# Reordering the instruction streams of a software-pipelined RWKV-7 layer on five engines

### What is the reference?

```python
xx = jnp.pad(x, ((0, 0), (1, 0), (0, 0)))[:, :Tx] - x
lo = jnp.tanh((x + xx * time_maa_x) @ maa_w1.T)            # in 4 groups of 32
xrg, xwa, xk, xv = x[None] + xx[None] * (lo @ maa_w2 + time_maa)
r = xrg @ Wr.T;  k = xk @ Wk.T;  v = xv @ Wv.T
g = jnp.tanh(xrg @ gate_w1.T) @ gate_w2
# decay w, gates a, ma, mk: low-rank products of xwa, xk; kk: k + low rank, normalised per head
k = k * ma + k * a * (1.0 - ma);  k = k * jnp.exp(w * mk);  b = -kk * a
def step(s, inp):                                          # per head, along time
    sa = jnp.einsum('bhij,bhj->bhi', s, a_)
    s = s * w_[:, :, None, :] + sa[..., None] * b_[:, :, None, :] + v_[..., None] * k_[:, :, None, :]
    return (s, jnp.einsum('bhij,bhj->bhi', s, q_))
y = groupnorm(y) * ln_w + ln_b + (sum(r * k * time_faaaa) * v)
x = x + (y * g) @ Wo.T
x2 = layernorm(x); x_scale = amax(abs(x2)) / 127.0         # per row
x = x + round(x2 / x_scale) @ weight_q.T * x_scale * weight_scale + bias
```

### What does the change do?

The pieces and their instructions are the same. The order within `tile_step` is another one on GpSimd, ScalarE, VectorE and TensorE, as the diff shows hunk by hunk in that order. On ScalarE the low-rank tanh of the next tile and the table load move with it.

```diff
--- before.py
+++ after.py
@@ -484,25 +484,26 @@
 
             def tile_step(i, mix=True, project=True, solve=True, finish=True):
                 j, m, n = i + 1, i - 1, i - 2
+                if mix:
+                    norm_rstd(j)
                 if solve:
                     bonus(m)
+                    state_queries(m)
                     weighted_bonus(m)
-                    state_queries(m)
-                if mix:
-                    norm_rstd(j)
+                if project:
+                    kept_keys(i)
+                if finish:
+                    add_bonus(n)
                 if solve:
                     bonus_values(m)
                 if project:
-                    kept_keys(i)
-                if finish:
-                    add_bonus(n)
+                    undecayed(i)
+                if finish:
+                    residual_bias(n)
                     norm2_rstd(n)
-                if project:
-                    undecayed(i)
                 if mix:
                     mixed_inputs(j, XWA, XRG)
                 if finish:
-                    residual_bias(n)
                     finish_rows(n)
 
             constants()
@@ -699,63 +700,63 @@
                 j, m, n = i + 1, i - 1, i - 2
                 if solve:
                     removal_pairs(m)
+                if project:
+                    keys(i)
+                if solve:
+                    key_pairs(m)
                 if finish:
                     squared_heads(n)
-                if solve:
-                    key_pairs(m)
-                if project:
-                    keys(i)
+                if project:
+                    a_gate(i)
+                    ma_gate(i)
+                if solve:
+                    value_pairs(m)
+                if project:
+                    mk_gate(i)
+                    squares(i)
+                if solve:
+                    power(m, 0)
+                if project:
+                    decay_gate(i)
                 if finish:
                     tables(EXP_LN)
                     log_variance(n)
                     inverse_deviation(n)
                 if project:
+                    log_sigmoid(i)
+                if mix:
+                    normalised(j)
+                if solve:
+                    power(m, 1)
+                if finish:
+                    head_affine(n)
+                if solve:
+                    power(m, 2)
+                if project:
+                    log_squares(i)
+                if mix:
+                    front_transposed(j)
+                if project:
+                    queries(i)
+                    key_decay(i)
+                    exponentials(i)
+                    values(i)
+                if mix:
                     tables(SIGMOID_TANH)
-                    ma_gate(i)
-                    a_gate(i)
-                if solve:
-                    power(m, 0)
-                if project:
-                    squares(i)
-                    decay_gate(i)
-                if solve:
-                    value_pairs(m)
-                    power(m, 1)
-                if finish:
-                    head_affine(n)
-                if project:
-                    mk_gate(i)
-                    tables(EXP_LN)
-                    log_sigmoid(i)
-                if solve:
-                    power(m, 2)
-                if project:
-                    log_squares(i)
-                    queries(i)
-                    exponentials(i)
-                if mix:
-                    normalised(j)
-                    front_transposed(j)
-                if project:
-                    values(i)
+                    low_rank(j)
                 if solve:
                     solution(m, 0)
                 if project:
-                    key_decay(i)
-                    tables(SIGMOID_TANH)
                     gate_hidden(i)
-                if mix:
-                    low_rank(j)
                 if solve:
                     output_gate(m)
+                    outputs(m, 0)
+                if finish:
+                    quantised(n)
+                if solve:
                     solution(m, 1)
-                if finish:
-                    quantised(n)
                 if mix:
                     hidden(j, 0)
-                if solve:
-                    outputs(m, 0)
-                if mix:
                     hidden(j, 1)
                 if solve:
                     outputs(m, 1)
@@ -1003,71 +1004,69 @@
 
             def tile_step(i, mix=True, project=True, solve=True, finish=True):
                 j, m, n = i + 1, i - 1, i - 2
+                if mix:
+                    norm_input(j)
                 if solve:
                     token_major_values(m)
+                    scores_b(m)
                 if finish:
                     head_variance(n)
-                if solve:
-                    scores_b(m)
+                if project:
+                    removal_keys(i)
+                if solve:
                     scores_k(m)
-                if project:
-                    removal_keys(i)
-                if solve:
                     bonus_rows(m)
-                if mix:
-                    norm_input(j)
-                if solve:
                     power(m, 0)
                 if project:
                     key_norm(i)
-                if solve:
-                    bonus_sums(m)
+                if mix:
+                    norm_shift(j)
                 if finish:
                     head_norm(n)
+                if project:
+                    decay_sums(i)
                 if solve:
                     power(m, 1)
                     token_major_keys(m)
                 if project:
-                    decay_sums(i)
+                    key_decay(i)
                 if finish:
                     gate_heads(n)
                 if solve:
+                    bonus_sums(m)
+                    power(m, 2)
+                if mix:
+                    shift_mix(j)
+                if project:
+                    removal_directions(i)
+                if solve:
+                    half_inverse(m)
+                if finish:
+                    residual(n)
+                if solve:
+                    right_hand_sides(m, 0)
+                    inverse(m)
+                if project:
+                    decayed(i)
+                if finish:
+                    quantiser(n)
+                    quantised_rows(n)
+                if solve:
+                    update_state(m, 0)
+                if mix:
+                    mixed_inputs(j, XWA, XWA)
+                if solve:
+                    right_hand_sides(m, 1)
+                if mix:
+                    mixed_inputs(j, XK, XV)
+                if solve:
                     bonus(m)
-                    power(m, 2)
-                if project:
-                    removal_directions(i)
-                if mix:
-                    norm_shift(j)
-                if solve:
-                    half_inverse(m)
-                    right_hand_sides(m, 0)
-                if project:
-                    key_decay(i)
-                if solve:
-                    inverse(m)
-                if project:
-                    decayed(i)
-                if mix:
-                    shift_mix(j)
-                if finish:
-                    residual(n)
-                if solve:
-                    update_state(m, 0)
-                if finish:
-                    quantiser(n)
-                if solve:
-                    right_hand_sides(m, 1)
-                if finish:
-                    quantised_rows(n)
-                if mix:
-                    mixed_inputs(j, XWA, XWA)
-                    mixed_inputs(j, XK, XV)
+                if mix:
+                    mixed_inputs(j, XRG, XRG)
+                if solve:
+                    update_state(m, 1)
                 if project:
                     undecayed(i)
-                if mix:
-                    mixed_inputs(j, XRG, XRG)
-                if solve:
-                    update_state(m, 1)
                 if finish:
                     feed_forward(n)
 
@@ -1324,66 +1323,66 @@
                     keys(i, [2, 3])
                 if solve:
                     scores_b(m)
+                if project:
+                    gates(i)
+                if solve:
                     scores_k(m)
                 if project:
-                    gates(i)
+                    decay_gate(i)
                 if solve:
                     power(m, 0)
                 if project:
-                    decay_gate(i)
+                    values(i, [0])
+                    values(i, [1])
                     queries(i, [0])
-                    values(i, [0])
                 if solve:
                     power(m, 1)
                 if project:
                     queries(i, [1])
+                    values(i, [2])
```

(130 more changed lines are left out.)

### What did one profiled run look like?

The page is one execution under the profiler, slowest core; times in us unless marked ns, Lnnn a source line. Parts: engine busy times, 40 slices in busy tenths (PEclk is TensorE's granted clock), DMA queues, the critical chain, the costliest instruction groups (busy, mean ns, idle before and its releaser), DMA issues.

```text
span 3365.5 us, 175696 instructions
## 1 busy us (share of the span) xinstructions
PE 2931.0 (87%) x80128; PEld 2550.6 (76%) x80128; DVE 2887.9 (86%) x5699; ACT 1831.5 (54%) x3457; POOL 1444.6 (43%) x1224
## 2 busy tenths in 40 slices
PE   6898888998888989888888888888988889888895
PEld 5777777787777777777777777777777778777774
DVE  4888898898898888898888988888888889889885
ACT  3555564564554555655555645555556556555452
POOL 5344344444353444444443543534434435435332
PEclk8999999999999999999999999999999999999997
DMA  3121221221211212212212212122122122122121
GB/s 115 46 60 38 53 56 36 58 55 36 60 46 45 60 37 53 59 38 53 56 38 56 52 39 60 39 52 60 37 53 56 38 56 56 38 56 48 43 53 36
DMA packets 92604, 170.69 MB, mean 51 GB/s; under 512 B 13908, under 2 KB 14932, under 8 KB 91864
## 3 DMA queue, kind: packets, MB, share of 16 engines
q1 hardware_dynamic: 91864, 159.45, 19.8%
HBM read 41.97 MB, written 16.78 MB: 17 GB/s over the span
## 4 chain that ended last, share of the span: by engine, by line
PE 63%; DVE 27%; issue 8%; DMA 1%; POOL 0%; ACT 0%; SPq 0%; POOLq 0%; DVEq 0%; ACTq 0%
PE bank L1101 22%; PE bank_a L1240 11%; PE bank L1301 8%; DVE stacked L938 4%; PE bank_a L1218 3%; PE bank_b L1218 3%; PE bank_b L1271 3%; DVE kt L859 3%; PE bank_a L1256 3%; PE bank_a L1248 2%; DVE x2n L985 2%; PE bank_b L1291 2%; DVE xm_rg L815 2%; DVE xm_k L815 2%; DVE xm_v L815 2%
## 5 line engine op out<-in xcount | busy, mean ns | idle before, releaser
L474 POOL TENSOR_TENSOR rs<-rs,minus_half 128x1 f32<-128x1 f32 x64 | 35.0, 548 | 1168.1 <-DVE rs L981 1168.1
L676 ACT ACT_TABLE_LOAD x256 | 328.4, 1283 | 4.6
L1240 PE MATMUL bank_a<-pw,w_ffn_int 32*32 32x64 f32 x16384 | 273.3, 216 | 57.3 <-issue 50.7
L1101 PEld LDWEIGHTS bank<-xm_k,w_k 128*128 128x128 f32 x2048 | 236.4, 194 | 107.8 <-issue 107.8
L1101 PE MATMUL bank<-xm_k,w_k 128*128 128x128 f32 x2048 | 246.6, 279 | 79.1 <-DVE xm_rg L815 77.4
L1101 PEld LDWEIGHTS bank<-xm_v,w_v 128*128 128x128 f32 x2048 | 269.6, 204 | 58.8 <-issue 53.1
L1240 PEld LDWEIGHTS bank_a<-pw,w_ffn_int 32*32 32x32 f32 x16384 | 242.9, 106 | 82.9 <-issue 60.4
L1101 PE MATMUL bank<-xm_v,w_v 128*128 128x128 f32 x2048 | 288.0, 291 | 14.2 <-issue 14.1
L1301 PE MATMUL bank<-w_o,yc 128*128 128x512 f32 x512 | 285.9, 663 | 9.3 <-DVE yc L780 9.3
L1101 PE MATMUL bank<-xm_rg,w_r 128*128 128x128 f32 x2048 | 257.6, 279 | 0.8 <-issue 0.7
L1101 PEld LDWEIGHTS bank<-xm_rg,w_r 128*128 128x128 f32 x2048 | 239.1, 192 | 8.2 <-issue 2.3
(11 more groups left out here) (198 smaller groups left out, 8621.9 us busy)
## 6 DMA issues: line engine op xcount, KB each, us to landing
streamed<-aq_state SPq DMA_DIRECT2D x128, 384.0 KB
streamed<-w_ffn_int SPq DMA_DIRECT2D x128, 384.0 KB, 5.3
xin<-in_x SPq DMA_DIRECT2D x128, 128.0 KB
xres<-in_x SPq DMA_DIRECT2D x128, 128.0 KB
out<-o_sb SPq DMA_DIRECT2D x128, 128.0 KB, 2.4
w_ffn_int<-in_weight_q SPq DMA_DIRECT2D x1, 2048.0 KB, 10.7
w_k<-in_Wk SPq DMA_DIRECT2D x1, 1024.0 KB
w_r<-in_Wr SPq DMA_DIRECT2D x1, 1024.0 KB
```

The costliest lines, as they stand in the source:

```text
L676: nc.scalar.preload_act_table_set(functions)
L1101: ins = mm(bank[:, o * n:(o + 1) * n], weights[:, k, o * P:(o + 1) * P], x[:, k].rearrange("p b t -> p (b t)"), start=(k == 0), stop=(k == ...
L1240: ins = mm(bank_a[q, 64 * n:64 * n + 64], pt[q, g, :], source[q, g, 0:2].rearrange("p j t -> p (j t)"), start=True, stop=True)
```

### How long did it take before?

| what | value |
|---|---|
| median of 3 runs | 3364.82 us (3361.93 to 3368.27) |
| profiled execution, its own time | 3367.22 us |
| its span in the trace | 3365.5 us |
| PE busy | 2931.0 us (87%), 80128 matmuls |
| DVE busy | 2887.9 us (86%) |
| ACT busy | 1831.5 us (54%) |
| POOL busy | 1444.6 us (43%) |
| mean granted TensorE clock | 0.977 |
| chain that ended last | PE 63%, DVE 27%, issue 8% |

### What did the forecast say?

The prediction took PE (TensorE) and DVE (VectorE), busy 87% and 86%, to bound a tile together, each waiting on the other. It summed 3365 - 200 - 30 + 100 to about 3235 us, between 3120 and 3370.

### Faster or slower?

Run time went down by 6.5%.

The kernel after takes 3143.82 us (median of 4 runs, 3135.14 to 3149.05), the kernel before 3363.38 us beside it: a ratio of 0.9346, 95% interval 0.9315 to 0.9377, some 220 us less. The later runs are read by their ratios too, since the kernel before took 3346 to 3360 us beside them; a difference of two ratios is put in us of the kernel before that ran beside.

A forecast was written before the change was run, and what follows sets the result against it.

The forecast's parts named there:

- VectorE's three old waits, 200 of 266.6 us back: VectorE's waits for half inverse, output projection and inverse, together 266.6 us; three quarters, 200 us, taken as recovered.
- GpSimd off the quantiser, 30 us: GpSimd's products moved earlier, off VectorE's quantiser scaling (1.17 against 0.45 us): two thirds of 0.72 us x 64 tiles, 30 us.
- New waits of 100 us because the output gate waits for the gate's tanh: ScalarE's gate tanh follows the first solution, delaying TensorE's output gate and first state update: 1.5 us a tile, about 100 us.
- TensorE's stalls and half clock left as they were: TensorE's stalls without a releaser and half clock after the gap ahead of the inverse: unchanged, small matmuls still coming as densely.
- The change removes no operation: Claim about the whole change: it only puts other VectorE work ahead of each of the three waits; no size given.
- The way to a slower kernel: Next tile's b and k after the last state update, longer serial chain: two 2 us waits a tile, 3450 us; slower: 0.15.

### Why was the prediction right, and which steps missed?

The forecast was 3235 us, faster by 130 us; measured were 3143.82 us, faster by 220 us. Direction and range held, the size was short.

**The main cause.** VectorE and TensorE hold each other up in turn, and the new order shortens VectorE's part of each tile in two ways: work that was ready is put ahead of its waits for TensorE, which fell by 228.7 us at the three places where it had stood most, and GpSimd is kept off the operations that others wait for. Each is shown by undoing it alone. With only the last two projection blocks and the residual put back behind the inverse, the kernel took 179 us more; with only GpSimd's three products (from which VectorE makes b and k of the next tile) and its addition of the residual's bias put back behind the root of the second layer norm, 108 us more. In the kernel before, the projection and residual moved alone gave 1.1%; GpSimd's products moved as well, 3.0%; b and k too, 4.3%; the whole change gave 6.5%. So no single move that was tried carries it. The parts undone one by one cost 5.4, 3.2, 2.5 and 2.2 points, which is more than the 6.5 they give together: each is worth more when the others are there.

**VectorE's three old waits, 200 of 266.6 us back: right.** The waits for the half inverse, the projection and the inverse went from 116.4, 84.4 and 65.8 us to 5.4, 6.4 and 26.1, which is 228.7 us. That the projection's blocks ahead of the inverse do it for the last two was shown by putting them back: 141.7 us for the projection and 85.7 for the inverse. The wait for the half inverse, the largest, is filled by the token shift and mix. In the three kernels before in which the other parts were moved but not these, it stayed at 98.1 to 116.0 us. With these put back late in the kernel after it was 34.8 us, but VectorE then stood 46.2 us for the norm of the keys just ahead of it, and took 52 us longer for the scaling that follows the norm. The removal directions, which the prediction counted as new work ahead of the half inverse, stood there already in the kernel before.

**GpSimd off the quantiser, 30 us: the term that was mis-sized.** The scaling did go from 1170 to 542 ns (40 us in all), but the prediction priced one operation where the whole list of VectorE's operations had to be read. k went from 1646 to 700 ns (61 us) and the decay's scan from 1691 to 1217 (30 us), while the token mix went from 351 to 569 ns (56 us worse) and the values less their mean (`vT`) from 874 to 1351 (31 us worse). VectorE's busy time fell by 80.9 us. And the place of the products mattered on the path: behind the root they slowed two scalings by the decay from 680 and 699 ns to 1146 and 1555, and the kernel by 108 us.

The Trainium skill, SBUF — State Buffer, section "Who interferes with whom", says that a VectorE instruction with two SBUF inputs contends with a GpSimd instruction that reads SBUF, and one with at most one SBUF input outside the two-port modes does not. By that rule, the trace agrees: k (two SBUF inputs) took 1646 ns beside an addition and 700 without, and the mixed inputs, which have one input in PSUM, 342 and 343 ns.

**New waits of 100 us because the output gate waits for the gate's tanh: wrong in its reason.** The output gate in a step belongs to the tile before, whose tanh is a step old. In the trace the order is the other way round: the output gate's matmuls start at 1624.05 us, and the tanh at 1625.31 has waited for them. New waits of about that size did come up, but that the sum fits is luck: at the state updates and right-hand sides VectorE waits 104 us more (58.8 + 19.9 + 38.9 - 13.4). The 58.8 us stand at the first state update, which the prediction had named, though for the tanh. VectorE's account then closes: 228.7 and 21.3 us (ScalarE's copy of the power) of waits less, 104 us more, 80.9 us less busy, 227 of the 228 us between the spans. Of the 98 us by which the spans differ beyond the forecast 130, 51 are busy time, 29 the three waits, and 21 the wait for ScalarE, which the prediction did not have; the new waits take 4 back.

**TensorE's stalls and half clock left as they were: wrong.** The stall without a releaser inside the inverse fell from 65.5 to 25.2 us. It followed the projection's blocks in every kernel: 19.5 to 27.5 us in all seven that have the four blocks ahead of the inverse, and 54.6 us in the one where two were put back behind it. VectorE's wait for the inverse contains this stall (in one tile of the kernel before, most of a wait of 2.04 us). What TensorE waits for in it is read in the last section. Over all stages TensorE's idle time without a releaser fell from 262.1 to 115.7 us. The half clock became rarer as well. In one tile of the kernel before, TensorE stood 1.71 us in the inverse and was then granted 0.51 (the 1.2 GHz level), and the projection block behind it took 2.08 us where two blocks ahead of it had taken 1.88; on average a projection matmul took 663 ns against 614 after. The trace of the kernel before has 154.1 us at this level in 30 stretches, of which 19 began in a gap inside the inverse or within 1.5 us of one; the kernel after has 81.9 us in 14 stretches, 4 of them there. TensorE's busy time fell by 57 us with the same matmuls. Had TensorE worked through these stretches without a pause, half of the difference would be what the clock gives back: at most 36 of the 228 us between the spans (an estimate from these times). By the same estimate the clock is at most 75 of the 179 us (232.2 us at the lower level with the two blocks put back) and at most 47 of the 108 us (174.9 us with GpSimd's products put back, where 24 of 39 stretches began at the wait for the updated state). How much came through the clock and how much through the waits was not separated further.

**"The change removes no operation": wrong.** On ScalarE two of four table loads a tile went away (256 to 128, 164 us of busy time), so the instructions do not stay the same, and the table load does not just move: the diff takes out two `tables` lines. In the kernel before ScalarE was busy 54% of the span, and the longest waits of VectorE and TensorE for it were 65 us and 18 us; what the loads are worth was not tried, so they stay open as a part of the gain.

**The way to a slower kernel did not come.** It was feared that b and k of the next tile, made after the last state update, would hold up the next tile's scores. They do not: TensorE's waits there are 4.1 us in all. Putting b and k back ahead of the last mixed input made the kernel 74 us slower, as the keys then wait 46.5 us and b takes 1354 ns.

### What carries over to other kernels?

When two engines alternate, list the waits of each and look behind every wait for work that was already ready; in this kernel a dense block ahead of a stage of small matmuls both filled the partner's wait and let the stage run through. Before moving such a block, look where the third engine's work will land: in this kernel the projection and residual moved alone gave 1.1%, since GpSimd's products came earlier with them and fell beside other operations, and 3.0% once these were moved too. Price contention over all operations of the engine, by their mean times with and without a neighbour, and by their place: where the slowed operation stood ahead of a wait, the wait was shorter by as much (57 us for the token mix), and where it stood between the inverse and the state update, the next engine waited longer. Prefer to put GpSimd beside operations that read PSUM.

### What did the hardware show that was not expected?

A VectorE operation of 0.70 us beside a GpSimd addition of 1.62 us took 1.66 us (k, in one tile of the kernel before), so the loss of 0.96 us is nearly the whole 1.11 us that the neighbour still had to run, and not a share of it. A short operation shows it best: a scaling of 128x16 elements, 175 ns on average in the kernel after and 488 before, took 0.77 us in a tile where it started at 284.83 us and GpSimd's product beside it ended at 285.56, and it ended within 0.05 us of that product. The loss fell on the one that began later: in one tile of the kernel before, `vT` began 0.01 us ahead of GpSimd's product, and they took 0.69 and 1.85 us; in one tile of the kernel after it began 0.50 us behind the product, and they took 1.35 and 1.30 us.

And a stage of 128 small matmuls stops in its middle with nothing to wait for (1.71 us after 116 of 128). The DMA trace points at the instructions themselves. Queue q8 brings 632 packets of 16 KB, and TensorE has 160256 matmuls and weight loads, so if the queue serves TensorE alone, a packet holds some 254 of them (an estimate), which is about one stage of 128 small matmuls with their weight loads. In the kernel before, 60 of the 61 gaps of over 0.3 us in the inverse end 1.2 to 1.6 us after such a packet has landed, and so do 17 of 18 in the kernel after; only 8% of the time lies so close behind a landing. TensorE then seems to use up its instructions in the small matmuls faster than they arrive, and the projection's few long matmuls (four in 1.98 us) give the next packet time to come. This is read from the traces; no run changed the number of instructions to test it.
